# A graph attention kernel: VectorE's round is turned, and the adjacency comes in pieces of 1024 columns

## What was changed

VectorE's step becomes a turn that begins between the sort and the split: codes of tile t + 1 are split and listed, then come the spill products and maxima of tile t - 1, with the two halves of the candidates of tile t + 2 around the maxima, then the sort of tile t + 2. The primary products of tile t stand in the lists (slots 0 to 3), the sort (4 to 10) and behind it (11 to 13), with a semaphore for each group. TensorE's order follows: the weighted sum first, the pack in one, `back` behind it, `finish` before `probs`. ScalarE keeps x1 before the softmax. GpSimd's carried gather goes behind slot 4 in place of slot 3. The adjacency is loaded by eight transfers of 1024 columns in place of two of 4096. The diff, cut to its core:

```diff
-EARLY = 7
+EARLY = 4
+MIDDLE = 11
-CHAIN_AT = 4
+CHAIN_AT = 5
+PIECES = 4
+    PIECE = N // (2 * PIECES)
@@ sync
+            def load_pieces(t, b, first):
+                for k in range(first * PIECES, (first + 1) * PIECES):
+                    sp.dma_start(adj_sb[:, b, k * PIECE:(k + 1) * PIECE],
+                                 adj[bass.ds(t * P, P), k * PIECE:(k + 1) * PIECE]).then_inc(adj_in[b], 16)
             def load_adj(t, half, b):
-                sp.dma_start(adj_sb[:, b, 0:N // 2], adj[bass.ds(t * P, P), 0:N // 2]).then_inc(adj_in[b], 16)
-                sp.wait_ge(adj_in[b], half * 32 + (16 if b else 0))
+                load_pieces(t, b, 0)
+                sp.wait_ge(adj_in[b], half * 32 * PIECES + (16 * PIECES if b else 16 - 16 * PIECES))
...
-                sp.dma_start(adj_sb[:, b, N // 2:N], adj[bass.ds(t * P, P), N // 2:N]).then_inc(adj_in[b], 16)
+                load_pieces(t, b, 1)
@@ gpsimd, gather
                 for s in range(PRIMARY):
+                    if s == EARLY and t >= 2:
+                        pool.wait_ge(weighted, t - 1)
+                        pool.sem_inc(settled, 1)
                     if s == CHAIN_AT and t >= 1:
-                        if t >= 2:
-                            pool.wait_ge(weighted, t - 1)
-                            pool.sem_inc(settled, 1)
                         chain(t, b, idx_all[:, t, CHAIN:CHAIN + 1])
...
-                    ).then_inc(early_gathered[b] if s < EARLY else late_gathered[b], 16)
+                    ).then_inc((early_gathered if s < EARLY else middle_gathered if s < MIDDLE else late_gathered)[b], 16)
@@ scalar: weigh signals part_weighed behind EARLY rows (before: PART = 7); step
                 if end:
                     root(t - 2, half - 1, b)
+                if end:
+                    keep_x1(t - 2, half - 1, b)
                 if attend:
                     softmax(t - 1, half - 1 + b, 1 - b)
-                if end:
-                    keep_x1(t - 2, half - 1, b)
@@ vector, sort_codes
-                    late_gathers(*prev)
+                    middle_gathers(*prev)
                     largest(codes[:, :], cand[:, :],
-                            lambda i: dot(EARLY + i - 1, prev[0], prev[2]) if 1 <= i < PRIMARY - EARLY - 2 else None)
+                            lambda i: dot(EARLY + i, prev[0], prev[2]) if i < MIDDLE - EARLY else None)
@@ vector: step(t) gives way to turn(t); shown without its cases at the ends
+            def turn(t):
+                    split_codes()
+                    found_cols((t + 1) % 2)
+                    norm_a(*of(t - 2))
+                    lists(*of(t + 1), of(t))
+                    norm_b(*of(t - 2))
+                    mask_primary(*of(t - 1))
+                    spill_dots(*of(t - 1))
+                    candidates(t + 2, 0, NCH // 2)
+                    maxima(*of(t - 1))
+                    candidates(t + 2, NCH // 2, NCH)
+                    spill_prob(*of(t - 1))
+                    spill_map(*of(t + 1))
+                    sort_codes(t + 2, of(t))
+                    late_gathers(*of(t))
+                    dot(MIDDLE, t, t % 2)
+                    spill_idx(*of(t + 1), lambda s: dot(s, t, t % 2))
@@ tensor: step(t) gives way to turn(t); shown without its cases at the ends
+            def turn(t, half, b):
+                    weighted_sum(t - 2, half - 1, b)
+                    spilled_rows(t - 1, half - 1 + b, 1 - b)
+                    pack(t + 2, half + 1, b, (0, 1))
+                    back(t - 1, half - 1 + b, 1 - b)
+                    finish(t - 2, half - 1, b)
+                    ends(t + 1, half + b, 1 - b)
+                    probs(t - 1, half - 1 + b, 1 - b)
+                    maps(t + 1, half + b, 1 - b)
```

More of the change, by code:

```diff
@@ L198, in adj_resnorm_kernel @@
         early_gathered = [sem("early_gathered0"), sem("early_gathered1")]
+        middle_gathered = [sem("middle_gathered0"), sem("middle_gathered1")]
         late_gathered = [sem("late_gathered0"), sem("late_gathered1")]
@@ L603, in hits @@
             def hits(t, half, b):
-                act.wait_ge(adj_in[b], half * 32 + (32 if b else 16))
+                act.wait_ge(adj_in[b], half * 32 * PIECES + (32 * PIECES if b else 16))
                 if not isinstance(t, int) or t >= 2:
@@ L663, in weigh @@
                 for s in range(PRIMARY):
-                    if s == PART and between is not None:
+                    if s == EARLY and between is not None:
                         keep_wh(*between)
                     done = act.activation(weighed[:, s, :], keys[:, b, s, 0:D], ACT.Copy, scale=prob[:, b, 0, s:s + 1])
-                    if s == PART - 1:
+                    if s == EARLY - 1:
                         done.then_inc(part_weighed, 1)
@@ L753, in restart_chain @@
                 count[0] = 0
+                for s in range(PRIMARY):
+                    dot_written[s] = 0
             def mark(ins):
@@ L796, in _, with candidates @@
             nc.vector.memset(step_end[:, :], 0.0).then_inc(w_ready, 1)
[L798 to L802, removed]
+            def candidates(t, c0=0, c1=NCH):
+                if c0 == 0:
+                    dve.wait_ge(packed, t + 1)
+                    dve.sem_inc(settled, 1)
+                for c in range(c0, c1):
                     at_c = c * CHUNK % 512
                     last = nc.vector.max(cand[:, 8 * c:8 * c + 8], ps_code[c * CHUNK // 512][:, at_c:at_c + CHUNK])
-                last.then_inc(cand_done, 1)
+                if c1 == NCH:
+                    last.then_inc(cand_done, 1)
             def largest(dst, src, between=None):
@@ L818, in largest, with sort_codes @@
                     dve.wait_ge(dve_chain, written)
-            def sort_codes(t, half, b, prev=None):
+            def sort_codes(t, prev=None):
                 dve.wait_ge(cand_done, t + 1)
@@ L952, in early_gathers, with middle_gathers @@
                 dve.sem_inc(settled, 1)
+            def middle_gathers(t, half, b):
+                dve.wait_ge(middle_gathered[b], half * (16 * (MIDDLE - EARLY)) + 16 * (MIDDLE - EARLY))
+                dve.sem_inc(settled, 1)
             def late_gathers(t, half, b):
-                dve.wait_ge(late_gathered[b], half * (16 * (PRIMARY - EARLY)) + 16 * (PRIMARY - EARLY))
+                dve.wait_ge(late_gathered[b], half * (16 * (PRIMARY - MIDDLE)) + 16 * (PRIMARY - MIDDLE))
                 dve.sem_inc(settled, 1)
             def dot(s, t, b):
-                if s >= 4:
+                if s >= 4 and dot_written[s - 4] > 0:
                     dve.wait_ge(dve_chain, dot_written[s - 4])
@@ L1029, in norm_b @@
                                         ALU.mult).then_inc(x1_ready, 1)
[L1031 to L1037, removed]
-                    for s in range(EARLY):
[L1039 to L1069, removed]
@@ new lines, in of @@
+            def of(t):
+                return (t, t // 2, t % 2)
+            def turn(t):
+                here, ahead = t < TILES, t + 1 < TILES
+                if ahead:
+                    split_codes()
+                    found_cols((t + 1) % 2)
+                if t >= 2:
+                    norm_a(*of(t - 2))
+                if ahead:
+                    lists(*of(t + 1), of(t))
+                elif here:
+                    early_gathers(*of(t))
+                    for s in range(EARLY):
+                        dot(s, t, t % 2)
+                if t >= 2:
+                    norm_b(*of(t - 2))
+                if t >= 1:
+                    mask_primary(*of(t - 1))
+                    spill_dots(*of(t - 1))
+                if t + 2 < TILES:
+                    candidates(t + 2, 0, NCH // 2)
+                if t >= 1:
+                    maxima(*of(t - 1))
+                if t + 2 < TILES:
+                    candidates(t + 2, NCH // 2, NCH)
+                if 1 <= t < TILES:
+                    spill_prob(*of(t - 1))
+                if ahead:
+                    spill_map(*of(t + 1))
+                if t + 2 < TILES:
+                    sort_codes(t + 2, of(t))
+                elif here:
+                    middle_gathers(*of(t))
+                    for s in range(EARLY, MIDDLE):
+                        dot(s, t, t % 2)
+                if here:
+                    late_gathers(*of(t))
+                    dot(MIDDLE, t, t % 2)
+                if ahead:
+                    spill_idx(*of(t + 1), lambda s: dot(s, t, t % 2))
+                elif here:
+                    dot(PRIMARY - 2, t, t % 2)
+                    dot(PRIMARY - 1, t, t % 2)
@@ L1071, in _ @@
             restart_chain()
-            candidates(0, 0, 0)
-            sort_codes(0, 0, 0)
+            candidates(0)
+            sort_codes(0)
             split_codes()
             found_cols(0)
[L1076 to L1090, removed]
+            lists(*of(0))
+            spill_map(*of(0))
+            candidates(1)
+            sort_codes(1)
```

(30 more changed lines are left out.)

## The computation

```python
scores = leaky_relu(x @ ks.T, 0.2)
attn = softmax(where(adj > 0, scores, -9e15), axis=1)
x = layernorm(x + attn @ ks)
```

```python
Wh = (x @ W).reshape(N, H, D)
e = leaky_relu(s_src[:, None, :] + s_dst[None, :, :], 0.2)
attention = softmax(where(adj > 0, e, -9e15), axis=1)
x = layernorm(x + elu(attention @ Wh))
```

## The kernel as it stood

| | |
|---|---|
| time, median of 3 (lowest to highest) | 3060.16 us (3058.08 to 3062.63) |
| the profiled execution: time, span | 3068.07 us, 3066.3 us |
| mean granted TensorE clock, share of full speed | 0.714 |
| busy: PE, PEld | 1836.2 us (60%), 1564.9 us (51%) |
| busy: DVE, ACT, POOL | 1849.1 us (60%), 1052.7 us (34%), 2094.5 us (68%) |
| chain that ended last, by engine | DVE 28%, POOL 27%, DMA 15%, issue 14%, PE 13% |

### Its profile

One profiled execution on the slowest core, in us unless ns is written; L12 is line 12 of the kernel. 1 busy time (PEld: TensorE's weight loads), 2 busy tenths in 40 slices (PEclk: granted clock), 3 DMA queues, 4 the chain that ended last, 5 costly groups with the idle time before them and its releaser, 6 DMA issues.

```text
span 3066.3 us, 40345 instructions
## 1 busy us (share of the span) xinstructions
PE 1836.2 (60%) x9988; PEld 1564.9 (51%) x10050; DVE 1849.1 (60%) x10858; ACT 1052.7 (34%) x2247; POOL 2094.5 (68%) x2187
## 2 busy tenths in 40 slices
PE   4777877777777777777775344444444444444444
PEld 2565666555655555565664343444444443444444
DVE  4776767777776777777783445454545445454544
ACT  4555555555656565656552000000000000000000
POOL 3666666666666666666674777777777777777775
PEclk7777777777778787777786666666666666666666
DMA  8556565555555555565631222222222222222222
GB/s 321 215 193 240 202 225 213 216 213 214 214 215 212 215 214 215 214 225 214 229 111 38 57 56 57 56 57 56 56 57 57 56 57 57 56 57 56 57 56 46
DMA packets 116483, 427.63 MB, mean 139 GB/s; under 512 B 40032, under 2 KB 64864, under 8 KB 99712
## 3 DMA queue, kind: packets, MB, share of 16 engines
q1 hardware_dynamic: 46656, 281.37, 23.8%
q0 software_dynamic: 69696, 145.11, 19.3%
HBM read 417.79 MB, written 8.52 MB: 139 GB/s over the span
## 4 chain that ended last, share of the span: by engine, by line
DVE 28%; POOL 27%; DMA 15%; issue 14%; PE 13%; ACT 1%; DVEq 0%; SPq 0%; POOLq 0%; ACTq 0%
POOL keys L589 20%; DMA keys<-in_L_gnn_ks_dram,idx_all 12%; DVE cand L804 4%; DVE prod L962 4%; PE ps_code L1263 4%; PE ps_y L1464 3%; POOL keys L584 3%; DVE cand L814 2%; DVE codes L812 2%; PE ps_score L1306 2%; POOL keys L546 2%; DMA keys<-wh_rows,idx_all 2%; POOL weighed L571 1%; DMA adj_sb<-in_adj_dram 1%; DVE keys L1157 1%
## 5 line engine op out<-in xcount | busy, mean ns | idle before, releaser
L546 POOL DMA_INDIRECT keys<-in_L_gnn_ks_dram,idx_all x896 | 860.6, 960 | 364.4 <-issue 255.9
L589 POOL DMA_INDIRECT keys<-wh_rows,idx_all x896 | 862.7, 963 | 273.2 <-issue 267.1
L1464 PE MATMUL ps_y<-keys,ident 128*128 128x128 f32 x1764 | 345.3, 384 | 328.0 <-DVE weighed L1187 328.0
L1464 PEld LDWEIGHTS ps_y<-keys,ident 128*128 128x128 f32 x1764 | 333.4, 295 | 343.9 <-DVE weighed L1187 177.9
L607 ACT ACTIVATE hit<-adj_sb 128x8192 bf16<-128x8192 int32 x63 | 442.3, 7021 | 25.8 <-DMA adj_sb<-in_adj_dram 25.8
L1439 PE MATMUL ps_score<-prob,to_spill 128*128 128x104 f32 x512 | 130.3, 435 | 436.1 <-ACT prob L715 436.1
L1137 DVE TENSOR_TENSOR e<-keys,src_all 128x56 f32<-128x56 f32 x64 | 16.0, 251 | 568.5 <-DMA keys<-wh_rows,idx_all 568.5
L1439 PEld LDWEIGHTS ps_score<-prob,to_spill 128*128 128x128 f32 x512 | 114.0, 328 | 447.1 <-ACT prob L715 447.1
L1354 PEld LDWEIGHTS ps_y<-weighed,ident 128*128 128x128 f32 x1764 | 306.3, 273 | 3.2 <-ACT weighed L672 3.2
L1354 PE MATMUL ps_y<-weighed,ident 128*128 128x128 f32 x1764 | 305.3, 354 | 2.9 <-ACT weighed L672 2.9
L711 ACT ACTIVATE to_row<-ps_toT 128x512 f32<-128x512 f32 x64 | 38.3, 598 | 747.0 <-PE ps_toT L1341 747.0
(11 more groups left out here) (175 smaller groups left out, 3881.8 us busy)
## 6 DMA issues: line engine op xcount, KB each, us to landing
adj_sb<-in_adj_dram SPq DMA_DIRECT2D x126, 2048.0 KB
keys<-in_L_gnn_ks_dram,idx_all POOLq DMA_INDIRECT x1088, 2.6
keys<-wh_rows,idx_all POOLq DMA_INDIRECT x1024, 2.6
wh_rows<-wh_sb SPq DMA_DIRECT2D x64, 66.0 KB
adj_sb<-in_adj_dram SPq DMA_DIRECT2D x4, 1024.0 KB, 9.1
x_sb<-in_x_dram SPq DMA_DIRECT2D x64, 64.0 KB
out_dram<-x SPq DMA_DIRECT2D x64, 64.0 KB, 1.5
weighed<-wh_rows,idx_all POOLq DMA_INDIRECT x64, 2.7
```

Of the source, the lines that this page charges most:

```text
L546: pool.indirect_dma_start(out=keys[:, b, s, 0:D], out_offset=None, in_=ks, in_offset=bass.IndirectOffsetOnAxis(ap=idx_all[:, t, s:s + 1], ...
L589: pool.indirect_dma_start(out=keys[:, b, s, :], out_offset=None, in_=wh_dram, in_offset=bass.IndirectOffsetOnAxis(ap=idx_all[:, t, s:s + 1 ...
L1464: mm(ps_y[:, 0:D], ident[:, :], keys[:, b, s, 0:D], start=(s == 0), stop=False)
```

## Expected

The prediction took the early-group loop to bound the first layer at 24.62 us a tile, and GpSimd at 21.3 afterwards. Taking 22.3, 2.3 us x 62 tiles is about 143 us off 3,060: 2,920 us, range 2,865 to 3,010.

## Measured

New time over old: 0.9496, so faster.

| | before | after |
|---|---|---|
| time, median (lowest to highest) | 3061.39 us (3058.08 to 3063.52), 4 runs | 2908.18 us (2901.55 to 2909.78), 4 runs |
| ratio, 95% interval | | 0.9496 (0.9479 to 0.9514) |
| profiled execution, span | 3066.3 us | 2906.2 us |

What follows compares the result with a forecast made beforehand.

Steps and rivals of the forecast that it cites:

- GpSimd binds: First layer, after the change: GpSimd's 17 gathers of 0.95 us with 0.30 between them bind, 21.3 us a tile.
- The loop that closes through the early group: First layer, 24.62 us a tile: lists wait for slots 4 to 6, issued behind spill indices and carried gather; regrouping opens it.
- the ring of weighing: First layer, about 18 to 23 us a tile: ScalarE's wait for the x1 transpose between softmax and weighing leaves it.
- The second ring: First layer: weighing, hits, whole pack, return product, maxima and softmax together take about 18 to 23 us, near GpSimd's 21.3.
- The smaller transfers: Adjacency loads: smaller transfers should let gathers land no later; the forecast gave them no gain.
- The slower side: Whole pack at the lower clock in the ScalarE and TensorE ring: 25.5 us a tile, 3,115 us; chance of slower 0.12.
- The sum: First layer: 22.3 us a tile, 2.3 us off 62 tiles, about 143 us; second layer untouched.

## Review

### Why the prediction was right, and where its steps missed

**The outcome and its cause.** The time fell from 3061.39 to 2908.18 us (0.9496, interval 0.9479 to 0.9514); the prediction was 2,920 us, within 2,865 to 3,010. The main cause, 81 of the 153 us, is that the gathers that VectorE's lists wait for no longer stand behind the spill indices: with the gathers regrouped alone (the early group cut from slots 0 to 6 to slots 0 to 3, the carried gather behind slot 4, and the signals that go with the groups) the kernel took 2986.66 us against 3067.51. The rest came with the new orders of VectorE, TensorE and ScalarE taken together. Both show as waits of GpSimd, which issues 17 gathers a tile: for the spill indices, which VectorE writes, and for ScalarE's weighing, which frees its buffers. These waits divide the tile as follows (interval between spill indices, GpSimd's two waits, all in us a tile, the rest by subtraction). The tiles are read from 300 to 1300 us of single traces, whose executions took, row by row, 3068.07, 2986.94, 3005.85, 2908.03, 2887.65 and 3164.66 us; the times are medians.

| kernel | time | tile | for spill indices | for weighing | rest |
|---|---|---|---|---|---|
| before | 3061.39 | 25.23 | 2.95 | 1.36 | 20.9 |
| before, groups of gathers alone | 2986.66 | 23.74 | 1.39 | 1.31 | 21.0 |
| before, pieces of 1024 columns alone | 3020.60 | 24.08 | 2.62 | 0.50 | 21.0 |
| after | 2908.18 | 22.56 | 1.25 | 0.14 | 21.2 |
| after, spill products ahead of the lists | 2887.65 | 22.20 | 0.91 | 0.07 | 21.2 |
| after, VectorE's old order | 3167.87 | 26.74 | 5.59 | 0.20 | 21.0 |

The rest, 20.9 to 21.2 us, is GpSimd's own work and the gaps between its gathers, much the same in every kernel; a tile is that plus its two waits. Since the rest is a subtraction, the table says where time shows, and the single changes say why: in the slow kernels these waits only pass on a ring that closes elsewhere.

**GpSimd binds at 17 gathers of 0.95 us and 0.30 between, 21.3 us a tile: right as the nearest floor.** The kernel after has 21.2 us and 1.4 us of waits over it, 22.56 us where 22.3 was forecast. It doesn't bind alone: GpSimd still waits for spill indices in most tiles, 55.3 us in 1,000.

**The loop that closes through the early group: right, but only half of the gain.** The prediction held that the lists wait for slots 4 to 6, which stand behind the carried gather and so behind the spill indices, and let that loop carry the whole gain. The regrouping alone gave 81 of the 153 us. The step that missed is that nothing but this loop stood between 24.62 us a tile and GpSimd's floor. The trace before had a second wait for the same transfers, the wait of VectorE's spill products for the carried gather (70.3 us beside the lists' 78.7), which the prediction never read, and the lists waited only in every second tile. With only the carried gather moved behind slot 6 the spill products' wait grew to 119.0 us, and the kernel took 3019.81 us.

**The other half comes with orders that work only together.** VectorE's turn starts between the sort and the split; TensorE's new order has the pack ahead of the return product (the matmuls that bring spilled scores back to their rows) and the x1 transpose right behind it; ScalarE keeps x1 ahead of the softmax. With all of these added to the regrouping (and the smaller transfers, which count for nothing in that order) the ratio goes from 0.9743 to 0.9496, and GpSimd's wait for weighing falls from 1.31 to 0.14 us a tile, as much as the difference of the two tiles (23.74 and 22.56 us). None of the three partial orders that were run pays: VectorE's old order in the kernel after took 3167.87 us, VectorE's turn with the other engines' old order 3319.99 us, and the regrouping with the new place of the x1 steps alone 3222.55 us. The 3319.99 us hold a wait of 5.8 us a tile that comes from one signal for both halves of the pack, so they overstate what the order itself costs. The prediction said that ScalarE's wait for the x1 transpose leaves the ring of weighing: right, since from the softmax to the first weighed row it took 4.62 us in a tile before and 0.46 us in one after. But it named no partner for that move: without the pack and VectorE's turn, the move turned the regrouping's 2986.66 us into 3222.55 us. How the second half divides between its parts stays open, since no run has one of them without the others' harm, and none has the new orders without the regrouping.

**The second ring, weighing, hits, pack, return product, maxima and softmax, at 18 to 23 us: right in size, though its terms add up to more.** As listed (4.3, 1.3, 7.0, the pack at 4.05 or 8.1, and 5 for the rest) they make 21.7 to 25.8 us. In the kernel after, one round from weighing to weighing took 22.40 us (867.34 to 889.74), of which 2.7 us are TensorE's wait ahead of the return product: 19.7 us without it, with the parts that were put at 5 us taking 2.9.

**The spill products behind the lists: not needed.** With them put back ahead of the lists the kernel took 2887.65 us in its one run, faster than any of the four of the kernel after (2901.55 at best), while VectorE's wait for the carried gather returned (86.5 us in 1,000). VectorE has that much slack there; GpSimd doesn't feel it.

**The smaller transfers got nothing in the forecast: right for this kernel.** With two transfers of 4096 columns the kernel after took 2912.26 us (0.9513, its interval overlaps). It would have been wrong for the kernel before, where the pieces alone bring 1.25%, 3020.60 us.

**The slower side, the whole pack in the ring at TensorE's lower clock: it didn't happen.** The pack ran right behind the weighted sum and the spilled rows, at 0.24 us a matmul and a granted clock of 1.00 (2.4 GHz), and ended 2.7 us before the return product's input was there. In a tile of the kernel before, its second half had followed a wait of TensorE of 2.7 us and the return product, at 0.45 us and a granted clock of 0.50 (1.2 GHz). The danger of a serial ring was real, though by another way: with VectorE's old order in the kernel after a ring of 25.9 us went, in the tile looked at, through weighted sum, pack and return product, with eight matmuls of the pack in 1.73 us; a second ring, through the carried gather and VectorE's spill products, was only 0.4 us shorter there.

**The sum: 143 us forecast, 153 measured, in part by luck.** The forecast took 24.62 us from one interval, where the mean over 63 is 25.10, and 22.3 where 22.43 came out; so the tile gives 168.1 us and not 143. Against it the first spill indices come 13.6 us later, since the codes of tile 1 are now sorted ahead of them, which the forecast left out, and 5.6 us come off behind the last. That makes 160.1 us, the difference of the two profiled executions; the one of the kernel before was 7 us above its median. So the misses of the forecast cancel in part, and the orders that brought half of the gain entered it only through the floor that the tile was to come near.

### What to carry to other kernels

When several engines pass a tile round, list each place where an engine waits for the same kind of transfer, in more than one tile, before naming the ring: here two places waited, and opening the loop through one gave half. An order on one engine is priced together with the orders of its partners; a reordering that pays with its partners cost 3 to 8% here without them. When an order loses, see first whether the wait is for data or for a signal that comes later than the data. Find the engine that has the least waits in the fastest variant (here GpSimd, with 21 us of its own work in 22.6), and judge a change by what it takes off that engine's waits, not by the waits it removes elsewhere.

### What the runs showed of the hardware that was not expected

In the kernel before, cutting the adjacency's transfers from 4096 to 1024 columns shortened the longest landings of gathers that meet them only from 7.33 and 7.40 us to 6.31 and 6.51 us, and still took 40 us off. In the kernel after it shortened none (7.41 us with the pieces, 7.31 without). The Trainium skill's "DMA: Bandwidth & Descriptors" (Queues, rings and completion order) says that each DMA engine goes round its queues a packet at a time; that a gather lands late while another queue's bulk flows agrees with the traces (7.40 us against a median of 2.6), and no run here shows the packet as the unit.
